# Layer 0 of a graph network on one core: a chunk's fold, turns and products placed one pair apart, two blocks to a turn

### What does this kernel compute?

```python
# layer 0
x_t = mlp2(x, W1n, b1n, W2n, b2n)                     # 64 -> 128 -> 64
e_t = mlp2(edge_attr, W1e, b1e, W2e, b2e)             # 32 -> 64 -> 64
agg = segment_sum(x_t[src] * e_t * dp_scale, dst)
h = layernorm(x + agg * res_w) * gamma + beta
x = layernorm(x + h)
# layer 1, 8 relations
rel_w = einsum('rb,bio->rio', w_comp, weight)         # 8 x 64 x 64
xw = einsum('ni,rio->rno', x, rel_w)
node = segment_sum(xw[edge_type, src] * edge_weight, dst) + h_bias
x = layernorm(x + relu(node))
```

### What does the change do?

A block's turn is done for two blocks at once: TensorE turns 128 columns (two blocks of 64 features) into 128 partitions, and all turns of a chunk go into one bank, from which ScalarE copies them with one copy for the four paired blocks and one for the fifth. The relation weights stand twice, on both halves of the partitions. Fold, norm, turns and the product parts each stand after another pair of the half, from the first to the fifth, with the last product in the next half after its first pair. The wait for a chunk's earlier store stands ahead of the first product's copy instead of the first turn's. At the layer's end products go through five banks, and the last chunk is folded and normed in a bank of its own.

```diff
...
-        ps_rel = [ps_fin, ps_agg1]
-        ps_rel_end = [ps_z, ps_agg1]
-        centred = ps_fin[:, 0 : CH * F].rearrange("p (b f) -> p b f", f=F)
-        inv_std = ps_fin[:, CH * F : CH * F + CH]
+        ps_rel = [ps_T, ps_fin]
+        ps_rel_end = [ps_T, ps_agg0, ps_agg1, ps_o[0], ps_o[1]]
+
+        def norm_places(bank):
+            return bank[:, 0 : CH * F].rearrange("p (b f) -> p b f", f=F), bank[:, CH * F : CH * F + CH]
...
+        def pending_chunk(engine, tabled, finished, work_on, last=False):
 
             with engine.If(engine.snap(tabled) < engine.snap(finished)):
-                work_on(engine.snap(tabled, min_val=0, max_val=CHUNKS - 2), part)
-                if part[1] == CH:
+                work_on(engine.snap(tabled, min_val=0, max_val=CHUNKS - 2))
+                if last:
                     engine.reg_add(tabled, tabled, 1)
...
+        TURN_AFTER, FIRST_AFTER, SECOND_AFTER = 2, 3, 4
         PARTS = ((0, 2), (2, 4), (4, CH))
-        LAST_PARTS = ((0, CH - 2), (CH - 2, CH))
-        END_PARTS = ((0, 2), (2, CH))
-        PART_AFTER = (2, 3, 4)
...
-            def rel_copies(c, part=None, banks=ps_rel):
-                lo, hi = part or (0, blocks_in(c))
-                made, of_rows = (last_fresh, last_rel_rows) if is_fixed(c) else (fresh, rel_rows)
-                if lo == 0:
-                    n = blocks_in(c)
-                    act.wait_ge(normed[0], c + 1)
-                    nc.scalar.copy(x_sb[:, bass.ds(c * CH, n), :], made[:, 0:n, :]).then_inc(x_kept, 1)
-                    if not is_fixed(c):
-                        act.wait_ge(table2_ready, c * 16)
+            def keep_and_turn(c):
+                made = last_fresh if is_fixed(c) else fresh
+                n = blocks_in(c)
+                act.wait_ge(normed[0], c + 1)
+                nc.scalar.copy(x_sb[:, bass.ds(c * CH, n), :], made[:, 0:n, :]).then_inc(x_kept, 1)
+                act.wait_ge(x_turned, c + 1)
+                act.sem_inc(copies_begun, 1)
+                g = n // 2
+                nc.scalar.copy(
+                    xT[:, 0:g, :], ps_fin[:, 0 : g * P].rearrange("p (g n) -> p g n", n=P)).then_inc(xT_ready, 1)
+                nc.scalar.copy(xT[0:F, g, :], ps_fin[0:F, g * P : (g + 1) * P]).then_inc(xT_ready, 1)
+
+            def rel_copies(c, part, banks=ps_rel):
+                of_rows = last_rel_rows if is_fixed(c) else rel_rows
+                if part[0] == 0 and not is_fixed(c):
+                    act.wait_ge(table2_ready, c * 16)
                     act.sem_inc(copies_begun, 1)
-
-                def turned(b):
-                    act.wait_ge(x_turned, c * CH + (b + 1))
-                    nc.scalar.copy(xT[:, b % 2, :], ps_xT[0:F, :]).then_inc(xT_ready, 1)
-
-                turned(lo)
-                for b in range(lo, hi):
-                    if b + 1 < hi:
-                        turned(b + 1)
+                for b in range(*part):
                     act.wait_ge(rel_made, c * CH + (b + 1))
-                    nc.scalar.copy(of_rows[:, b, :], banks[b % 2][:, :]).then_inc(rel_staged, 1)
+                    nc.scalar.copy(of_rows[:, b, :], banks[b % len(banks)][:, :]).then_inc(rel_staged, 1)
+
+            def copies_of(part, banks=ps_rel):
+                return lambda c: rel_copies(c, part, banks)
...
             def half_of_layer0(k, pairs):
                 for u, p in enumerate(pairs):
                     step(p)
+                    if u == 0:
+                        pending_chunk(act, tabled, copied, copies_of(PARTS[2]), last=True)
+                        next_chunk(act, copied, limit, k, lambda c: copy0(c, k))
                     if u == NORM_AFTER:
                         next_chunk(act, rooted, limit, k, roots0)
-                    if u in PART_AFTER:
-                        part_of_chunk(act, tabled, limit, k, PARTS[PART_AFTER.index(u)], rel_copies)
+                    if u == TURN_AFTER:
+                        pending_chunk(act, tabled, copied, keep_and_turn)
+                    if u == FIRST_AFTER:
+                        pending_chunk(act, tabled, copied, copies_of(PARTS[0]))
+                    if u == SECOND_AFTER:
+                        pending_chunk(act, tabled, copied, copies_of(PARTS[1]))
...
+            later_chunks(act, tabled, copied, limit, table_of_chunk, finish0)
+            pending_chunk(act, tabled, copied, keep_and_turn)
+            root((CHUNKS - 1) * 2 + 1, REST)
+            pending_chunk(act, tabled, copied, copies_of((0, 1), ps_rel_end))
+            root((CHUNKS - 1) * 2 + 2, REST)
+            pending_chunk(act, tabled, copied, copies_of((1, CH), ps_rel_end), last=True)
+            keep_and_turn(CHUNKS - 1)
+            rel_copies(CHUNKS - 1, (0, REST), ps_rel_end)
...
+                bank = ps_z if l == 0 and is_fixed(c) else ps_fin
+                if l == 1 or not is_fixed(c):
+                    pe.wait_ge(fin_read[l], c + 1)
+                if l == 0 and not is_fixed(c):
+                    pe.wait_ge(rel_staged, c * CH + (CH - 1))
...
-            def rel_products(c, part=None, banks=ps_rel):
-                lo, hi = part or (0, blocks_in(c))
-                made = last_fresh if is_fixed(c) else fresh
-
+            def turn_chunk(c):
+                made, n = last_fresh if is_fixed(c) else fresh, blocks_in(c)
                 pe.wait_ge(normed[0], c + 1)
+                if is_fixed(c):
+                    pe.wait_ge(xT_ready, c * 2)
                 pe.sem_inc(products_begun, 1)
-
-                def turned(b):
+                for b in range(0, n, 2):
+                    two = made[:, b : min(b + 2, n), :].rearrange("p b f -> p (b f)")
+                    last = nc.tensor.matmul(
+                        ps_fin[0 : min(2, n - b) * F, b // 2 * P : (b // 2 + 1) * P], two, ident[:], start=True, stop=True)
+                last.then_inc(x_turned, 1)
+
+            def rel_products(c, part, banks=ps_rel):
+                for b in range(*part):
+                    f, bank = slice(b % 2 * F, (b % 2 + 1) * F), banks[b % len(banks)]
+                    if b == 0:
+                        pe.wait_ge(rel_staged, c * CH + CH)
+                        pe.wait_ge(xT_ready, c * 2 + 2)
+                        pe.sem_inc(products_begun, 1)
+                    elif b >= len(banks):
+                        pe.wait_ge(rel_staged, c * CH + (CH + b + 1 - len(banks)))
                     nc.tensor.matmul(
-                        ps_xT[0:F, :], made[:, b, :], ident[:], start=True, stop=True,
-                    ).then_inc(x_turned, 1)
-
-                turned(lo)
-                for b in range(lo, hi):
-                    pe.wait_ge(xT_ready, c * CH + (b + 1))
-                    if b + 1 < hi:
-                        turned(b + 1)
-                    if b >= lo + 2:
-                        pe.wait_ge(rel_staged, c * CH + (b - 1))
-                    nc.tensor.matmul(
-                        banks[b % 2][:, :], xT[:, b % 2, :], rel_w[:].rearrange("p r f -> p (r f)"), start=True, stop=True,
+                        bank[:, :], xT[f, b // 2, :], rel_w[f].rearrange("p r f -> p (r f)"), start=True, stop=True,
                     ).then_inc(rel_made, 1)
-                pe.wait_ge(rel_staged, c * CH + hi)
+
+            def products_of(part, banks=ps_rel):
...
-                    if u in PART_AFTER:
-                        part_of_chunk(
-                            pe, tabled, limit, k, PARTS[PART_AFTER.index(u)], rel_products)
+                    if u == 0:
+                        pending_chunk(pe, tabled, done, products_of(PARTS[2]), last=True)
+                        next_chunk(pe, done, limit, k, finish0)
+                    if u == TURN_AFTER:
+                        pending_chunk(pe, tabled, done, turn_chunk)
+                    if u == FIRST_AFTER:
+                        pending_chunk(pe, tabled, done, products_of(PARTS[0]))
+                    if u == SECOND_AFTER:
+                        pending_chunk(pe, tabled, done, products_of(PARTS[1]))
...
+            later_chunks(pe, tabled, done, limit, table_of_chunk, finish_whole0)
             finish0(CHUNKS - 1)
-            for part in END_PARTS:
-                pending_chunk(pe, tabled, done, part, products_at_end)
-            rel_products(CHUNKS - 1, banks=ps_rel_end)
-
+            pending_chunk(pe, tabled, done, turn_chunk)
+            pending_chunk(pe, tabled, done, products_of((0, CH), ps_rel_end), last=True)
+            turn_chunk(CHUNKS - 1)
+            rel_products(CHUNKS - 1, (0, REST), ps_rel_end)
+            pe.wait_ge(rel_staged, CHUNKS * CH + REST)
...
```

More of the change, by code:

```diff
@@ L136, in bass_gnn_resnorm_d2_kernel @@
         at_w += 2 * CH * F
-        xT = work[0:F, at_w : at_w + 2 * P].rearrange("p (r n) -> p r n", r=2)
-        at_w += 2 * P
         norm_stats = work[:, at_w : at_w + 2 * CH].rearrange("p (k b) -> p k b", k=2)
@@ L149, in bass_gnn_resnorm_d2_kernel @@
         at_terms = 4 * RCH * ST + TILES * J
```

(115 more changed lines are left out.)

### What does the profiler show before the change?

The page is one execution under the profiler, slowest core; times in us unless marked ns, Lnnn a source line. Parts: engine busy times, 40 slices in busy tenths (PEclk is TensorE's granted clock), DMA queues, the critical chain, the costliest instruction groups (busy, mean ns, idle before and its releaser), DMA issues.

```text
span 5201.4 us, 30888 instructions
## 1 busy us (share of the span) xinstructions
PE 2177.8 (42%) x6978; PEld 1419.0 (27%) x6979; DVE 1635.1 (31%) x3392; ACT 324.3 (6%) x686; POOL 3006.5 (58%) x3223
## 2 busy tenths in 40 slices
PE   5345455455555565555466212222322222222323
PEld 5223233333333333333233111111212112122212
DVE  4223333233333333233333112222232222233224
ACT  2000000001010011011011000000000000000000
POOL 6656655555555555555530766666666666666662
PEclk8666677677776776677776556566565656656656
DMA  4111111111111111111111111111111111111110
GB/s 98 27 31 36 26 31 39 31 40 41 30 40 39 41 49 39 39 34 49 39 39 38 27 22 23 24 24 23 25 24 24 23 26 24 24 24 25 24 24 16
DMA packets 199540, 169.58 MB, mean 33 GB/s; under 512 B 82780, under 2 KB 135152, under 8 KB 199250
## 3 DMA queue, kind: packets, MB, share of 16 engines
q0 software_dynamic: 100032, 102.60, 10.4%
q1 hardware_dynamic: 98930, 64.45, 4.1%
q10 hardware_dynamic: 288, 0.07, 0.0%
HBM read 134.80 MB, written 32.10 MB: 32 GB/s over the span
## 4 chain that ended last, share of the span: by engine, by line
another core or an unknown queue 45%; issue 18%; PE 18%; DVE 12%; DVEq 3%; ACT 2%; POOL 1%; ACTq 1%; DMA 0%; SPq 0%; POOLq 0%
PE ps_agg L1449 8%; DVE acc L1060 3%; PE ps_z L1425 3%; DVE work L1049 3%; DVE work L1147 2%; PE ps_o L1441 2%; PE ps_fin L1538 1%; DVEq L1039 1%; PE ps_agg L1538 1%; POOL rows L639 1%; DVE hid L1110 1%; PE ps_T L1527 1%; PE ps_o L1434 1%; PE ps_fin L1509 1%
## 5 line engine op out<-in xcount | busy, mean ns | idle before, releaser
L1449 PE MATMUL ps_agg<-work 128*128 128x256 f32 x3128 | 1140.1, 530 | 1754.7 <-DVE work L1147 1057.0
L1449 PEld LDWEIGHTS ps_agg<-work 128*128 128x128 f32 x3128 | 805.8, 270 | 2143.1 <-DVE work L1147 1175.5
L639 POOL DMA_INDIRECT rows<-rel_table,row_ix x800 | 757.4, 947 | 589.3 <-issue 237.6
L639 POOL DMA_INDIRECT rows<-node_table,acc x760 | 720.1, 948 | 596.6 <-DVE work L1147 376.9
L1060 DVE TENSOR_TENSOR acc<-acc,ps_agg 64x128 f32 x1564 | 445.7, 285 | 1932.9 <-remote 1428.1
L639 POOL DMA_INDIRECT acc<-node_table,acc x763 | 722.2, 947 | 538.0 <-DVE work L1147 315.4
L639 POOL DMA_INDIRECT acc<-rel_table,row_ix x763 | 721.6, 946 | 362.6 <-issue 230.8
L1049 DVE TENSOR_TENSOR work<-ps_x,rel 128x1024 f32<-128x1024 f32 x392 | 479.1, 1222 | 242.1 <-issue 168.3
L1110 DVE SCALAR_TENSOR_TENSOR hid<-ps_z,b1e_c,low 128x512 f32<-128x512 f32 x196 | 147.0, 750 | 1243.0 <-ACT low L700 968.0
L1425 PE MATMUL ps_z<-attrT,W1e_d 128*128 128x256 f32 (+1 forms) x784 | 375.6, 612 | 25.6 <-issue 25.6
L1434 PE MATMUL ps_o<-b2e,ones 3*128 3x512 bf16 x196 | 93.2, 476 | 622.4 <-DVE hid L1110 415.5
(11 more groups left out here) (143 smaller groups left out, 957.7 us busy)
## 6 DMA issues: line engine op xcount, KB each, us to landing
attr<-in_edge_attr_dram SPq DMA_DIRECT2D x39, 640.0 KB
rel_table<-acc SPq DMA_DIRECT2D x19, 1280.0 KB
rows<-rel_table,row_ix POOLq DMA_INDIRECT x800
acc<-node_table,acc POOLq DMA_INDIRECT x763
acc<-rel_table,row_ix POOLq DMA_INDIRECT x763
rows<-node_table,acc POOLq DMA_INDIRECT x760
node_table<-work SPq DMA_DIRECT2D x24, 128.0 KB, 2.0
out_dram<-x_sb SPq DMA_DIRECT2D x19, 160.0 KB
```

The source lines that it names most:

```text
L639: nc.gpsimd.indirect_dma_start(ring[t % RING][0:n, j, :], None, table, bass.IndirectOffsetOnAxis(ap=lists[0:n, t, j : j + 1], axis=0),).th ...
L1449: last = nc.tensor.matmul(bank[:, at : at + 2 * P], data[:, 2 * jj : 2 * jj + 2, :], hot[:, 2 * jj : 2 * jj + 2, :], start=(jj == 0), stop ...
```

### How fast was the old version?

| | |
|---|---|
| median of 3 runs | 5185.02 us |
| profiled execution: time, span | 5203.31 us, 5201.4 us |
| TensorE matmul busy | 2177.8 us (42%) |
| VectorE busy | 1635.1 us (31%) |
| ScalarE busy | 324.3 us (6%) |
| GpSimd busy (its gathers) | 3006.5 us (58%) |
| granted TensorE clock, share of full | 0.66 |

### Faster or slower?

The edit saved 3.0% of the run time.

The changed kernel takes 5029.74 us (median of 8 runs, 5014.88 to 5044.0) against 5182.98 us (8 runs, 5166.79 to 5200.72): a ratio of 0.9703, 95% interval 0.9683 to 0.9723, or 153 us less. The two profiled executions, spans 5201.4 and 5013.5 us, are 188 us apart, since the one of before (5203.31 us) lies above its eight runs and the one of after (5015.35 us) low among its own; what follows splits these 188 us.

A forecast was written before the change was run, and what follows sets the result against it. Layer 0 was taken to be bound by row gathers and the pauses between them. About 95 us from the loop's chunks and 10 us at the layer's end, less about 15 us, gave 5095 us, range 4990 to 5200.

The forecast's parts named there:

- The end of the layer: Layer 0's end: five banks and merged turns should make 24 us of copies and last blocks into about 14.
- what bounds layer 0: Layer 0: the kernel runs at the pace of GpSimd's row gathers and pauses, about 68 us per half of 40.
- ScalarE's standstill: Layer 0's loop: ScalarE's stand of about 17.6 us, with or without a chunk, was taken to stay where it is.
- the term of 6 us for each of some 16 chunks: Layer 0's loop: 4 to 5 us of block-by-block exchange plus about 1.5 us for later parts saved, about 95 us.
- the one of 17.56 us until 1602.53: ScalarE standstill in a half without a chunk, cited as showing that the chunk's work does not cause the standstill.
- turns and products are issued without TensorE waiting: Chunk work in layer 0: turns issued without a wait leave two copies, about 0.5 us, and the activation after the standstill.
- The slower case: Layer 0's loop: new branches add a standstill of about 10 us to each of 19 rounds, 190 us; slower 0.19.
- What more conditional blocks cost: Layer 0: six conditional blocks per half, not five, and the later fold and store take back about 15 us.

### Why the direction was right and the size short

The main cause of the 153 us: GpSimd, whose gathers set the pace of layer 0, waits less often for long. Its pauses for a free ring slot fell from 659.8 to 502.6 us in the profiled executions, because the 15 pauses of 14.5 to 17.2 us, one in most halves with a chunk and 247 us together, are gone and none is over 9.8 us. Pauses of 6 us or less rose from 31 to 146 us and take a part of this back. The end of the layer fell from 149.4 to 119.8 us. The pauses became shorter both by where the chunk's work stands and by how it is handed over: with the merged turns in the old places the kernel took 5066.11 us, with the old turns in the new places 5086.14 us, and the kernel before 5181.06 us beside them.

- The way was seen rightly: what bounds layer 0 is the gathers plus the pauses between them, and the measured 5029.74 us lies in the range of 4990 to 5200 us around the 5095 us predicted, though the saving is 153 us and not 90. Gathers are 1.25 us apart in both kernels; only the pauses changed.
- The step that failed is the statement that ScalarE's standstill stays where it is, after its copy of the new x and before the first turned block. In the kernel before, 15 of ScalarE's 46 idle stretches of 15 us or more between 300 and 2700 us ended at the copy of a turned block; in the changed one a single one of 44 does so, and 10 end at a chunk's norm, where one did. That end was the dearest. In one such pause GpSimd waited 3.80 us to the first turned copy, 5.23 us of TensorE and ScalarE going to and fro to the activation, and 7.71 us more to the gather, since TensorE, held there too, had not run the next pair's sums ahead: 16.74 us. In one that now ends at a norm the pair's activation had been made before it: VectorE resumed 2.99 us after GpSimd's stop, and the pause was 6.56 us, until 1612.25. In one that ends at a plain activation, 25.77 us long, the pause is 9.31 us (4.03 us to the activation, 5.28 us to the gather), much as in the kernel before (9.30 us behind a standstill of 27.64 us).
- So the term of 6 us for each of some 16 chunks, 95 us, was too small; the pauses fell by 157 us. It counted the exchange block by block behind a standstill that stays, and not that the standstill would leave the exchange, nor TensorE's sums. A standstill by itself also makes no pause: the one of 17.56 us until 1602.53, which the prediction set beside the first, ended while gathers went out 1.25 us apart. With the merged turns kept in the old places the pauses fell by 103 us, about the 95 us that were counted, and the kernel took 5066.11 us; with the old block-by-block turns merely moved on by a pair they fell by 127 us, and it took 5086.14 us. The two overlap, since both act on the same pauses.
- That turns and products are issued without TensorE waiting was right but is the smaller part: with those waits put back the kernel took 5063.84 us, 34 us more than the changed one.
- The end of the layer was put at 10 us and gave 30. The stretch that was to shrink from 24 to 14 us, from the last full chunk's first copy to the last product's copy, shrank from 24.4 to 9.5 us, 15 us. The rest lies ahead of it: from the last gather to that first copy it is 106.1 us instead of 122.6 us. With merged turns and the five banks in the old places the whole gain stayed (120.4 us), with moved turns, unmerged and with two banks at the end, none did (154.7 us); merged turns and banks were not tested apart.
- The slower case, in which new branches add a standstill to each round (about 5285 us), did not come: ScalarE's long idle stretches are 44 instead of 46. What more conditional blocks cost, put at 15 us with the later fold and store, cannot be read apart. Register loads ahead of the conditions, put back, cost nothing that can be measured (5022.73 us).

Not settled is why standstills move with the places, and what they are. The trace names only "remote" for them, and no run here took them away.

### What carries over to other kernels?

Where a producer with a ring sets the pace, look at what its consumer does in the time from the end of a stall to the first slot that it frees, and move side work out of that stretch; where the work stands can be worth as much as how short it is. Two engines that hand small blocks to and fro in program order hold up everything queued behind them when one of them stalls, so hand over all blocks at once and let the wait stand a step later. Two changes that shorten the same pause do not add up, so test each alone.

### What was not expected of the hardware?

Most of ScalarE's long standstills end soon after GpSimd stops issuing gathers: of its idle stretches of 15 us or more, 35 of 46 in the kernel before and 29 of 44 in the changed one end in a pause of GpSimd. In these two and the three with merged turns in the old places, with old turns moved on and with TensorE held, the median over the pauses of more than 6 us (300 to 2900 us) from the end of the last gather's issue to ScalarE's next instruction is 3.3 to 4.0 us, and from there to the next gather 5.27 us. A standstill of 25.77 us in the changed kernel began at 1554.96 us while GpSimd was issuing and ended 4.03 us after it stopped. VectorE often resumes with ScalarE, as here at 1639 us in the kernel before, between a chunk's fold and its norm:

```profile
1639.30 1.31 DVE L1060 TENSOR_TENSOR acc<-acc,ps_agg 64x128 f32 x4 [11.10 <-remote]
1639.34 0.69 ACT L700 ACTIVATE low<-ps_z,b1e_low 128x512 f32<-128x512 f32 x1 [14.72 <-remote]
```

A long standstill fills the ring and so brings on a pause itself, and the rest end while gathers go out, so a pause is not needed. In the kernel before ScalarE resumed at 1602.53 us, after 17.56 us, between these two:

```profile
1601.82 0.94 POOL L639 DMA_INDIRECT acc<-node_table,acc  x1 [0.30 <-issue]
...
1603.07 0.95 POOL L639 DMA_INDIRECT acc<-node_table,acc  x1 [0.30 <-issue]
```

The trace has a DMA queue of instructions; its row for 1500 to 2000 us of the kernel before is

```profile
q14 instruction: 23, 0.19, 0.1%
```

23 packets (their share of the DMA engines last), some 8 KB each. The Trainium skill, in "Runtime: NRT & Kernel Launch", section "Instruction fetch mechanics", says that a taken branch whose target lies outside the two pages of instructions that an engine holds has to wait for a fetch of the target page. A loop round of many conditional blocks that ScalarE and VectorE skip would fit that, and so would a standstill that moves with the code's places, but no run here shows it, nor why such a fetch would last until the gathers pause.

As far as the trace records packets, it speaks against fetches. In 14 of the 15 idle stretches of ScalarE that end at a turned block's copy no packet of that queue starts, and in none of the 46 of 15 us or more does one start in the last 3 us, though the median packet takes 0.47 us. The pages of all six kernels count the same 279 packets, while their standstills lie at different places.
